# Perceiver layer in fp32 on one core: the score maxima of every second key tile are added by VectorE in place, not by TensorE

## The chip, the core and the metric

The kernel runs on one core of a Trainium2 chip. The metric is the device time of one execution in microseconds (us): the median of the runs, and one profiled execution beside them. Engines are named as in the profile: PE is TensorE, with PEld its weight loads; DVE is VectorE, ACT is ScalarE, POOL is GpSimd, SP is SyncE, which issues the DMAs.

## What is computed

One perceiver layer on x (256 rows of 1024) with a context of 4096 rows: cross-attention, self-attention and a feed-forward with adapters, each behind a layer norm and a residual. The change lies in the cross-attention alone. The reference there, cut to what matters:

```python
kv = concat([context, latents])                      # 4096 + 256 keys
q, k, v = latents @ Wq, kv @ Wk, kv @ Wv             # 32 heads, 8 key heads, 128 wide
q, k = rms_norm(q, q_norm_w), rms_norm(k, k_norm_w)
scores = einsum("bhgqd,bhkd->bhgqk", q, k) / sqrt(128)
probs = softmax(scores, axis=-1)
out = einsum("bhgqk,bhkd->bhgqd", probs, v) @ Wo
```

## The kernel before, in words

Keys, values and queries are projected first and stored. The function `cross_attention` (line 881) then works in 16 units of two heads (512 query columns: two heads by 256 rows), and each unit in 17 steps of two key tiles of 128 keys; n = 17 u + s numbers the steps. Scores stand with the keys on the partitions and the queries on the columns, one tile to one PSUM bank of 512 words; the score tiles go round banks 0 to 4, the output of a unit gathers in bank 5, and banks 6 and 7 are taken in turn by "slots", small products put beside the main work.

fp32 products are made from high and low parts, so a score tile takes three matmuls (`PASSES`, line 54). A softmax needs the maximum of each query. It is taken from a coarser product one unit ahead: 34 slots of a unit (kind "max", line 1014) hold scores of the next unit with the queries on the partitions, VectorE reduces each (`chunk_maximum`, line 1160), and at step 15 `spike_of` (lines 1166 and 1169) makes the negative maxima and a diagonal of them, `spike`. As the maxima vary along the columns of a score tile, a fourth matmul into each score tile, ones by the diagonal (line 1056), spreads and adds them.

TensorE's order in a step is written out by hand (lines 1091 to 1104): score tile 0, slot 0, score tile 1, slot 1, three matmuls that weigh the values with the first half of the probabilities of step n - 2, slot 2 where there is one, three more for the second half. `MAX_PLACES` (line 769) puts two maxima in a step, three in steps 6, 8 and 10, one in step 15, and none in step 16. Slot 2 of step 2 takes the column sums of the previous unit, slot 2 of step 4 spreads their inverses. A slot's product waits until the slot two before it has been used (line 1029).

Score tile 1 signals `s_s`. ScalarE then makes, for both tiles at once, the exponential in place in PSUM (line 1119), a plain copy to SBUF for the sums (line 1132), and the rounded high part (line 1139). Each of the three is one instruction, or two where the pair of banks is split over banks 4 and 0 (`pair_parts`, line 758). VectorE subtracts the high part for the low part (line 1193, `low_probs`). POOL adds the plain copies (line 997), and after step 6 splits the previous unit's output (lines 850 and 852), which SP stores.

VectorE's order in a step (lines 1216 to 1231) is: use slot 0, the low parts of step n - 1, use slot 1, use slot 2, and at some steps more: at step 1 it takes the unit's output (line 831), at step 2 it inverts the sums and makes a diagonal of them (lines 834 and 838), at step 4 it scales the output (line 844), at step 15 it makes the maxima diagonal. A score tile may be written once its bank has been read to the end: tile 1 of step n waits for the low parts of step n - 2 (line 1046).

The last unit has no maxima. There VectorE also makes the plain copy (line 1207, `last_copy`), right behind the low parts, and score tiles wait for it too (line 1047); at steps 3, 5, 7 and 9 ScalarE and VectorE split pieces of the output weights (lines 198 and 202). From step 8 on, TensorE puts products of the output projection behind the steps 8, 10, 13 and 15 (line 182); they need the outputs of earlier units, the last of which SP stores and loads again in this unit (lines 857 and 192).

Before unit 0 its 34 maxima are made alone (lines 1087 to 1089 and 1210 to 1214).

Of the kernel before, what the change touches and what calls it, by code (L numbers as in the profile page):

```python
# [26 lines left out]
ALU = mybir.AluOpType  # L27
# [3 lines left out]
P = 128  # L31
BANK = 512
# [732 lines left out]

MAX_CHUNKS = CTX // BANK
MAX_SLOTS = ROW_TILES * UNIT_HEADS * MAX_CHUNKS + 2
SUM_AT, SPREAD_AT = (2, 2), (4, 2)
MAX_PLACES = ([(s, place) for s in range(STEPS - 1) for place in range(3 if s in (6, 8, 10) else 2)])[:MAX_SLOTS]


def slot_numbers():

    slots = {}
    for u in range(UNITS):
        work = {}
        if u < UNITS - 1:  # L780
            work.update({at: ("max", k) for k, at in enumerate(MAX_PLACES)})
        if u > 0:
            work[SUM_AT] = ("sum", 0)
            work[SPREAD_AT] = ("spread", 0)
        for at in sorted(work):
            slots[(u, *at)] = (len(slots), *work[at])
    return slots
# [93 lines left out]
def cross_attention(core, shared, out, own, q_scratch, k_scratch, v_scratch, o_scratch):  # L881
# [2 lines left out]

    nc, ps = core.nc, core.psum
    O_BANK, AUX = Outputs.O_BANK, 6
    LAST = UNITS - 1
# [24 lines left out]
    s_used = core.sem("x_slots_used")  # L914
    s_max = core.sem("x_max")
    s_spike = core.sem("x_minus_max_diagonal")
    s_s = core.sem("x_scores")
    s_exp = core.sem("x_exp")
    s_copy = core.sem("x_probs_copied")
# [18 lines left out]
    with nc.Block() as block:  # L938
# [69 lines left out]
        @block.tensor  # L1008
        def _(eng):
            def maxima(u, k, bank):  # L1010

                for c, chunk, at in max_columns(k):
                    width = at.stop - at.start
                    mm = eng.matmul(ps[:, bank, at], queries[:, u % 3, 0, c * P:(c + 1) * P],  # L1014
                                    keysT_hi[u // 2 % 2][:, chunk * BANK:chunk * BANK + width], start=True, stop=True)
                return mm

            def wait_unit(u):
                eng.wait_ge(s_q[u % 3], 16 * (u // 3 + 1))
                if u % 2 == 0:  # L1020
                    eng.wait_ge(s_khi[u // 2 % 2], 16 * (u // 4 + 1))

            def beside(u, s, place):

                if (u, s, place) not in SLOTS:
                    return
                number, kind, k = SLOTS[(u, s, place)]
                bank = AUX + number % 2
                wait(eng, s_used, number - 1)
                if kind == "max":  # L1030
                    if k == 0:
                        wait_unit(u + 1)
                    mm = maxima(u + 1, k, bank)
                elif kind == "sum":
                    mm = outputs.sums(eng, u - 1, bank)
                else:
                    mm = outputs.spread(eng, u - 1, bank)
                mm.then_inc(s_slot, 1)

            def scores(u, s, t):  # L1040

                n = STEPS * u + s
                bank = (2 * n + t) % 5
                if n == 0:
                    eng.wait_ge(s_fmax, MAX_SLOTS)
                wait(eng, s_lo, n - 2 + t)
                wait(eng, s_lcopy, n - 2 + t - LAST_PAIR)
                if u % 2 == 0 and t == 0 and s in (0, EARLY):
                    eng.wait_ge(s_klo[s // EARLY], 16 * (u // 2 + 1))
                at = slice((2 * s + t) * P, (2 * s + t + 1) * P)  # L1050
                for i, (k, q) in enumerate(PASSES):
                    eng.matmul(ps[:, bank, :], (keysT_hi[u // 2 % 2], keysT_lo)[k][:, at], queries[:, u % 3, q, :],  # L1052
                               start=(i == 0), stop=False)
                if s == 0 and t == 0:
                    eng.wait_ge(s_spike, u + 1)
                mm = eng.matmul(ps[:, bank, :], ones_r[:, :], spike[:, u % 2, :, :].rearrange("p c n -> p (c n)"),  # L1056
                                start=False, stop=True)
                if t == 1:
                    mm.then_inc(s_s, 1)

            def weigh_values(n, t):

                u, s = n // STEPS, n % STEPS
                if t == 0:
                    eng.wait_ge(s_lo, n + 1)
                    if s == 0:
                        wait(eng, outputs.s_oc, u)
                    if u % 2 == 0 and s in (0, EARLY):
                        eng.wait_ge(s_v[s // EARLY], 16 * (u // 2 + 1))
                for i, (v, p) in enumerate(PASSES):  # L1070
                    mm = eng.matmul(ps[:, O_BANK, :], values[:, v, 2 * s + t, :], probs[p][:, n % 3, t, :],  # L1071
                                    start=(s == 0 and t == 0 and i == 0), stop=(s == STEPS - 1 and t == 1 and i == 2))
                if t == 1:
                    mm.then_inc(s_pv, 1)

            def project(t, c, g):
                if (t, c, g) == (0, 0, 0):
                    eng.wait_ge(s_used, len(SLOTS))
                if (t, c, g) == (1, 0, 0):
                    eng.wait_ge(s_lcopy, STEPS - 1)  # L1080
                eng.wait_ge(out.s_o[c], 16)
                eng.wait_ge(out.s_wlo, out.HEADS * c + g + 1)
                return out.product(eng, ps, c, t, g, (c, g) == (0, 0), False)

            eng.wait_ge(s_ones, 1)
            wait_unit(0)
            for k in range(MAX_SLOTS):
                wait(eng, s_fmax, k - 4)
                maxima(0, k, k % 5).then_inc(s_first, 1)

            for u in range(UNITS):
                for s in range(STEPS):
                    n = STEPS * u + s
                    scores(u, s, 0)
                    beside(u, s, 0)
                    scores(u, s, 1)
                    beside(u, s, 1)
                    if n >= 2:
                        weigh_values(n - 2, 0)
                    beside(u, s, 2)  # L1100
                    if n >= 2:
                        weigh_values(n - 2, 1)
                    if u == LAST and s in PRODUCT_AT:
                        project(0, *PRODUCT_AT[s])
            weigh_values(PAIRS - 2, 0)
            weigh_values(PAIRS - 2, 1)
            project(1, 0, 0)
            project(1, 0, 1).then_inc(out.s_mm, 1)
            project(1, 1, 0)
            weigh_values(PAIRS - 1, 0)  # L1110
            weigh_values(PAIRS - 1, 1)
            project(1, 1, 1).then_inc(out.s_mm, 1)

        @block.scalar
        def _(eng):
            def exponential(n):
                eng.wait_ge(s_s, n + 1)
                for banks, tiles in pair_parts(n):
                    ins = eng.activation(ps[:, banks, :], ps[:, banks, :], ACT.Exp)  # L1119
                ins.then_inc(s_exp, 1)  # L1120
# [34 lines left out]
        def _(eng):  # L1155
            def chunk_maximum(u, k, bank):
                columns = max_columns(k)
                c, chunk = columns[0][0:2]
                count = len(columns)
                return eng.tensor_reduce(peaks[:, u % 2, c:c + count, chunk],  # L1160
                                         ps[:, bank, :].rearrange("p (c n) -> p c n", c=count), AX.X, ALU.max)
# [10 lines left out]
            def use(u, s, place):  # L1172

                if (u, s, place) not in SLOTS:
                    return
                number, kind, k = SLOTS[(u, s, place)]
                bank = AUX + number % 2
                eng.wait_ge(s_slot, number + 1)
                if kind == "max":
                    ins = chunk_maximum(u + 1, k, bank)  # L1180
                elif kind == "sum":
                    ins = outputs.invert(eng, bank)
                else:
                    ins = outputs.norm(eng, u - 1, bank)
                ins.then_inc(s_used, 1)
                if kind == "sum":
                    eng.wait_ge(s_used, number + 1)
                    outputs.diagonal(eng)
# [10 lines left out]
            def last_copy(s):  # L1199
# [7 lines left out]
                    ins = eng.tensor_copy(target[:, tiles, :], ps[:, banks, :])  # L1207
                ins.then_inc(s_lcopy, 1)

            for k in range(MAX_SLOTS):  # L1210
                eng.wait_ge(s_first, k + 1)
                chunk_maximum(0, k, k % 5).then_inc(s_fmax, 1)
            eng.wait_ge(s_fmax, MAX_SLOTS)
            spike_of(0)

            for u in range(UNITS):
                for s in range(STEPS):
                    n = STEPS * u + s
                    use(u, s, 0)
                    if n > 0:  # L1220
                        low_probs(n - 1)
                    use(u, s, 1)
# [931 lines left out]
```

## Time and profile before

| what | us |
|---|---|
| median of 3 runs | 2262.28 |
| lowest and highest of them | 2260.88, 2268.5 |
| profiled execution, its own time | 2266.92 |
| span of the profiled execution | 2265.0 |
| cross-attention, first score to last of line 1056 | about 931 to 1955 |

The span runs from the first to the last instruction. In the timeline a row gives the start and the duration of one instruction, or of several of the same kind merged (x2); what stands in brackets is the engine's idle time before it and what ended that. Matmuls are pipelined, and a matmul's row lasts longer than the distance to the next one's start.

### The profile page before, as it was taken

What the parts mean: (1) busy time and instruction counts of PE and PEld (TensorE: products, weight loads), DVE (VectorE), ACT (ScalarE), POOL (GpSimd) and SP (SyncE); (2) the same over time, 40 slices, a digit from 0 to 9 for tenths busy, and PEclk for the clock granted to TensorE, in tenths of its full rate; (3) what the DMA queues carried; (4) which work ended last, traced back from release to release, by engine and by line L of the source; (5) the groups of instructions that cost most, each with busy time, mean ns of one, the idle gap of its engine ahead of it and who ended that gap; (6) DMA issues with size and microseconds to landing.
All of it is one profiled execution on the core that took longest, in us unless ns stands there. A gap on an engine that the chain in (4) does not pass through costs nothing. (4 is left out here: it accounts for less than half of the span.)

```text
span 2265.0 us, 26177 instructions
## 1 busy us (share of the span) xinstructions
PE 2173.0 (96%) x10022; PEld 1777.1 (78%) x10022; DVE 1192.2 (53%) x1514; ACT 1123.3 (50%) x1419; POOL 761.7 (34%) x364
## 2 busy tenths in 40 slices
PE   7999999999999988899999999999999998988789
PEld 5888888888888877688888888888888886766567
DVE  5322222222222256767667776666766767545654
ACT  4111111111111144488877778888787776432643
POOL 0100000000000001266666666666666666300000
PEclk9999999999999999899999999999999999999899
DMA  7343434343434377304021221304031221284232
GB/s 242 93 139 93 139 93 139 93 139 93 139 93 121 110 258 268 146 10 177 19 109 78 82 114 40 156 10 177 19 119 68 81 103 40 72 300 147 77 69 93
DMA packets 207609, 258.02 MB, mean 114 GB/s; under 512 B 24577, under 2 KB 166145, under 8 KB 200353
## 3 DMA queue, kind: packets, MB, share of 16 engines
q1 hardware_dynamic: 207520, 256.85, 34.1%
q8 instruction: 55, 0.90, 0.2%
q14 instruction: 34, 0.27, 0.0%
HBM read 167.69 MB, written 89.13 MB: 113 GB/s over the span
## 5 line engine op out<-in xcount | busy, mean ns | idle before, releaser
L997 POOL TENSOR_TENSOR probs_sums<-probs_sums,probs_copies 128x1024 f32<-128x1024 f32 x256 | 620.6, 2424 | 383.6 <-ACT probs_copies L1132 350.6
L1160 DVE TENSOR_REDUCE chunk_max<-psum 128x1 f32<-128x512 f32 (+1 forms) x544 | 366.1, 685 | 261.5 <-PE psum L1014 261.5
L1071 PE MATMUL psum<-probs_part,values 128*128 128x512 f32 x1632 | 434.6, 394 | 0.0
L1119 ACT ACTIVATE psum<-psum 128x1024 f32<-128x1024 f32 x326 | 277.6, 866 | 239.8 <-PE psum L1056 239.7
L426 PE MATMUL psum<-wk_part,key_rowsT_part 128*128 128x512 f32 x1632 | 382.1, 393 | 9.9 <-DVE wk_part L622 9.9
L426 PEld LDWEIGHTS psum<-wk_part,key_rowsT_part 128*128 128x128 f32 x1632 | 305.9, 189 | 72.6 <-issue 9.9
L1071 PEld LDWEIGHTS psum<-probs_part,values 128*128 128x128 f32 x1632 | 304.5, 188 | 68.0 <-issue 7.2
L1193 DVE TENSOR_TENSOR probs_part<-psum,probs_part 128x1024 fp32r<-128x1024 f32 x326 | 333.9, 1038 | 32.7 <-ACT probs_part L1139 32.6
L401 POOL TENSOR_TENSOR rms_small<-rms_small,minus_half 128x8 f32<-128x8 f32 x42 | 68.8, 1637 | 816.6 <-DVE rms_small L642 816.6
L1052 PE MATMUL psum<-queries,keysT_hi 128*128 128x512 f32 x1088 | 337.8, 392 | 4.4 <-DVE chunk_max L1160 2.2
L1139 ACT ACTIVATE probs_part<-psum 128x1024 fp32r<-128x1024 f32 x326 | 281.7, 885 | 0.4
L1132 ACT ACTIVATE probs_copies<-psum 128x1024 f32<-128x1024 f32 (+1 forms) x288 | 249.3, 883 | 7.7
L1052 PEld LDWEIGHTS psum<-queries,keysT_hi 128*128 128x128 f32 x1088 | 204.3, 189 | 47.7 <-issue 2.7
L1014 PE MATMUL psum<-keysT_hi,queries 128*128 128x512 f32 (+1 forms) x576 | 217.3, 394 | 5.3 <-ACT ones_f32r L1142 4.2
L1052 PE MATMUL psum<-queries,keysT_lo 128*128 128x512 f32 x544 | 212.8, 391 | 0.0
L1056 PE MATMUL psum<-minus_max_diagonal,ones_f32r 128*128 128x512 f32 x544 | 212.6, 391 | 0.0
L639 DVE TENSOR_REDUCE rms_small<-squares 128x8 f32<-128x1024 f32 x42 | 51.2, 1219 | 278.5 <-ACT squares L530 278.5
L530 ACT ACTIVATE squares<-psum 128x1024 f32<-128x1024 f32 x42 | 43.1, 1027 | 311.6 <-PE psum L426 296.1
L426 PE MATMUL psum<-wv_part_last,key_rowsT_part 128*128 128x512 f32 x816 | 191.7, 390 | 1.6 <-DVE wv_part_last L622 1.6
L426 PE MATMUL psum<-wv_part_first,key_rowsT_part 128*128 128x512 f32 x816 | 191.4, 390 | 0.8 <-DVE wv_part_first L622 0.8
L426 PEld LDWEIGHTS psum<-wv_part_last,key_rowsT_part 128*128 128x128 f32 x816 | 153.0, 188 | 34.5 <-DVE wv_part_last L622 2.9
L426 PEld LDWEIGHTS psum<-wv_part_first,key_rowsT_part 128*128 128x128 f32 x816 | 152.9, 188 | 33.8 <-DVE wv_part_first L622 2.3
(174 smaller groups left out, 2007.6 us busy)
## 6 DMA issues: line engine op xcount, KB each, us to landing
k_scratch<-q_part SPq DMA_DIRECT2D x68, 512.0 KB, 6.0
values<-v_scratch SPq DMA_DIRECT2D x8, 2304.0 KB, 8.6
v_scratch<-w_raw SPq DMA_DIRECT2D x34, 512.0 KB, 4.6
v_scratch<-v_out SPq DMA_DIRECT2D x34, 512.0 KB, 3.4
keysT_hi<-k_scratch SPq DMA_DIRECT2D x8, 2176.0 KB, 11.1
key_rows<-in_ctxT SPq DMA_DIRECT2D x32, 512.0 KB, 6.4
values<-v_scratch SPq DMA_DIRECT2D x8, 2048.0 KB, 9.1
wo_raw<-in_Wo SPq DMA_DIRECT2D x16, 1024.0 KB, 7.2
```

Source lines behind the costliest of these rows:

```text
L401: eng.tensor_tensor(small[:, 2, :], small[:, 1, :], core.minus_half[:, :], ALU.pow).then_inc(s_rms, 1)
L426: mm = eng.matmul(ps[:, bank + half, :], rowsT[s][:, par, k, :], piece(m, k)[:, half * BANK:(half + 1) * BANK], start=(k == 0 and n == 0), ...
L997: eng.tensor_tensor(sums[:, u % 2, :, :], sums[:, u % 2, :, :], copies[:, adds(u, s) % 2, :, :], ALU.add).then_inc(s_add, 1)
L1014: mm = eng.matmul(ps[:, bank, at], queries[:, u % 3, 0, c * P:(c + 1) * P], keysT_hi[u // 2 % 2][:, chunk * BANK:chunk * BANK + width], st ...
L1052: eng.matmul(ps[:, bank, :], (keysT_hi[u // 2 % 2], keysT_lo)[k][:, at], queries[:, u % 3, q, :], start=(i == 0), stop=False)
L1056: mm = eng.matmul(ps[:, bank, :], ones_r[:, :], spike[:, u % 2, :, :].rearrange("p c n -> p (c n)"), start=False, stop=True)
L1071: mm = eng.matmul(ps[:, O_BANK, :], values[:, v, 2 * s + t, :], probs[p][:, n % 3, t, :], start=(s == 0 and t == 0 and i == 0), stop=(s == ...
L1119: ins = eng.activation(ps[:, banks, :], ps[:, banks, :], ACT.Exp)
L1132: ins = eng.activation(target[:, tiles, :], ps[:, banks, :], ACT.Copy)
L1139: ins = eng.activation(probs[0][:, n % 3, tiles, :], ps[:, banks, :], ACT.Copy)
L1160: return eng.tensor_reduce(peaks[:, u % 2, c:c + count, chunk], ps[:, bank, :].rearrange("p (c n) -> p c n", c=count), AX.X, ALU.max)
L1193: ins = eng.tensor_tensor(probs[1][:, n % 3, tiles, :], ps[:, banks, :], probs[0][:, n % 3, tiles, :].bitcast(F32), ALU.subtract)
```

## The change

For the second key tile of each step the fourth matmul goes. In its place VectorE adds the negative maxima to the score bank, in place, by an operation `less_maxima` that stands between the use of slot 0 and the low parts of the step before; ScalarE's exponential waits for it (`s_less`) and no longer for `s_s`. The first tile keeps its matmul, now in the helper `spread_maxima`.

The rows that VectorE adds come from SBUF (`minus_rows`, two buffers of 128 x 512). They are filled once for each unit: in slot 2 of step 16 (`SHIFT_AT`) the helper spreads the next unit's diagonal into a slot bank, and VectorE copies the bank to SBUF (`take_maxima`). For unit 0 this is done ahead of the first step, in bank 5.

```diff
--- before.py
+++ after.py
@@ -765,7 +765,7 @@
 
 MAX_CHUNKS = CTX // BANK
 MAX_SLOTS = ROW_TILES * UNIT_HEADS * MAX_CHUNKS + 2
-SUM_AT, SPREAD_AT = (2, 2), (4, 2)
+SUM_AT, SPREAD_AT, SHIFT_AT = (2, 2), (4, 2), (STEPS - 1, 2)
 MAX_PLACES = ([(s, place) for s in range(STEPS - 1) for place in range(3 if s in (6, 8, 10) else 2)])[:MAX_SLOTS]
 
 
@@ -779,6 +779,8 @@
         work = {}
         if u < UNITS - 1:
             work.update({at: ("max", k) for k, at in enumerate(MAX_PLACES)})
+        if u < UNITS - 1:
+            work[SHIFT_AT] = ("shift", 0)
         if u > 0:
             work[SUM_AT] = ("sum", 0)
             work[SPREAD_AT] = ("spread", 0)
@@ -914,6 +917,10 @@
     s_used = core.sem("x_slots_used")
     s_max = core.sem("x_max")
     s_spike = core.sem("x_minus_max_diagonal")
+    s_mspread = core.sem("x_first_minus_max_spread")
+    s_mrows = core.sem("x_minus_max_rows")
+    s_less = core.sem("x_scores_less_max")
+    minus_rows = core.sbuf("minus_max_rows", [P, 2, BANK], stack=own)
     s_s = core.sem("x_scores")
     s_exp = core.sem("x_exp")
     s_copy = core.sem("x_probs_copied")
@@ -1031,6 +1038,9 @@
                     if k == 0:
                         wait_unit(u + 1)
                     mm = maxima(u + 1, k, bank)
+                elif kind == "shift":
+                    eng.wait_ge(s_spike, u + 2)
+                    mm = spread_maxima(u + 1, bank, True)
                 elif kind == "sum":
                     mm = outputs.sums(eng, u - 1, bank)
                 else:
@@ -1049,14 +1059,18 @@
                     eng.wait_ge(s_klo[s // EARLY], 16 * (u // 2 + 1))
                 at = slice((2 * s + t) * P, (2 * s + t + 1) * P)
                 for i, (k, q) in enumerate(PASSES):
-                    eng.matmul(ps[:, bank, :], (keysT_hi[u // 2 % 2], keysT_lo)[k][:, at], queries[:, u % 3, q, :],
-                               start=(i == 0), stop=False)
-                if s == 0 and t == 0:
-                    eng.wait_ge(s_spike, u + 1)
-                mm = eng.matmul(ps[:, bank, :], ones_r[:, :], spike[:, u % 2, :, :].rearrange("p c n -> p (c n)"),
-                                start=False, stop=True)
-                if t == 1:
+                    mm = eng.matmul(ps[:, bank, :], (keysT_hi[u // 2 % 2], keysT_lo)[k][:, at], queries[:, u % 3, q, :],
+                                    start=(i == 0), stop=(t == 1 and i == 2))
+                if t == 0:
+                    if s == 0:
+                        eng.wait_ge(s_spike, u + 1)
+                    spread_maxima(u, bank, False)
+                else:
                     mm.then_inc(s_s, 1)
+
+            def spread_maxima(u, bank, start):
+                return eng.matmul(ps[:, bank, :], ones_r[:, :], spike[:, u % 2, :, :].rearrange("p c n -> p (c n)"),
+                                  start=start, stop=True)
 
             def weigh_values(n, t):
 
@@ -1087,6 +1101,8 @@
             for k in range(MAX_SLOTS):
                 wait(eng, s_fmax, k - 4)
                 maxima(0, k, k % 5).then_inc(s_first, 1)
+            eng.wait_ge(s_spike, 1)
+            spread_maxima(0, O_BANK, True).then_inc(s_mspread, 1)
 
             for u in range(UNITS):
                 for s in range(STEPS):
@@ -1114,7 +1130,7 @@
         @block.scalar
         def _(eng):
             def exponential(n):
-                eng.wait_ge(s_s, n + 1)
+                eng.wait_ge(s_less, n + 1)
                 for banks, tiles in pair_parts(n):
                     ins = eng.activation(ps[:, banks, :], ps[:, banks, :], ACT.Exp)
                 ins.then_inc(s_exp, 1)
@@ -1178,6 +1194,8 @@
                 eng.wait_ge(s_slot, number + 1)
                 if kind == "max":
                     ins = chunk_maximum(u + 1, k, bank)
+                elif kind == "shift":
+                    ins = take_maxima(u + 1, bank)
                 elif kind == "sum":
                     ins = outputs.invert(eng, bank)
                 else:
@@ -1207,16 +1225,33 @@
                     ins = eng.tensor_copy(target[:, tiles, :], ps[:, banks, :])
                 ins.then_inc(s_lcopy, 1)
 
+            def take_maxima(u, bank):
+                return eng.tensor_copy(minus_rows[:, u % 2, :], ps[:, bank, :])
+
+            def less_maxima(u, s):
+                n = STEPS * u + s
+                bank = (2 * n + 1) % 5
+                eng.wait_ge(s_s, n + 1)
+                if s == 0:
+                    if u == 0:
+                        eng.wait_ge(s_mrows, 1)
+                    else:
+                        eng.wait_ge(s_used, SLOTS[(u - 1, *SHIFT_AT)][0] + 1)
+                eng.tensor_tensor(ps[:, bank, :], ps[:, bank, :], minus_rows[:, u % 2, :], ALU.add).then_inc(s_less, 1)
+
             for k in range(MAX_SLOTS):
                 eng.wait_ge(s_first, k + 1)
                 chunk_maximum(0, k, k % 5).then_inc(s_fmax, 1)
             eng.wait_ge(s_fmax, MAX_SLOTS)
             spike_of(0)
+            eng.wait_ge(s_mspread, 1)
+            take_maxima(0, O_BANK).then_inc(s_mrows, 1)
 
             for u in range(UNITS):
                 for s in range(STEPS):
                     n = STEPS * u + s
                     use(u, s, 0)
+                    less_maxima(u, s)
                     if n > 0:
                         low_probs(n - 1)
                     use(u, s, 1)
```

## Rows read from the trace of the kernel before

**Rows 1.** The page, part 1: busy us, share of the span, instructions.

```profile
PE 2173.0 (96%) x10022; PEld 1777.1 (78%) x10022; DVE 1192.2 (53%) x1514; ACT 1123.3 (50%) x1419; POOL 761.7 (34%) x364
```

**Rows 2.** Windows of cross-attention: busy us by engine, granted clock, DMA share.

```profile
1400.00:1464.00 64.00, 64.00 (x288) 52.83 (x287) 44.83 (x62) 51.18 (x62) 42.76 (x20) 1.00 0.41 157
...
1885.00:1957.00 72.00, 62.20 (x262) 50.10 (x261) 48.81 (x47) 36.90 (x43) 40.92 (x19) 0.93 0.15 52
```

**Rows 3.** Instructions of lines 1056 and 1169: count, ns min/median/max, first and last start.

```profile
L1056 PE MATMUL psum<-minus_max_diagonal,ones_f32r x544: 388/389/628, 931.9 to 1955.0; 128*128 128x512 f32 x182
...
L1169 DVE TENSOR_TENSOR minus_max_diagonal<-ident,minus_max x16: 691/693/693, 930.7 to 1878.7; 128x512 fp32r<-128x512 f32 x16
```

**Rows 4.** Timeline of one step with two maxima: start, duration in us, engine, line.

```profile
1449.02 0.61 PE L1052 MATMUL psum<-queries,keysT_hi 128*128 128x512 f32 x2
...
1449.93 0.39 PE L1014 MATMUL psum<-keysT_hi,queries 128*128 128x512 f32 x1
...
1450.36 0.69 DVE L1160 TENSOR_REDUCE chunk_max<-psum 128x1 f32<-128x512 f32 x1 [1.02 <-PE psum L1014]
...
1450.84 0.39 PE L1056 MATMUL psum<-minus_max_diagonal,ones_f32r 128*128 128x512 f32 x1
...
1450.96 1.21 DVE L1193 TENSOR_TENSOR probs_part<-psum,probs_part 128x1024 fp32r<-128x1024 f32 x1
...
1451.26 1.01 ACT L1119 ACTIVATE psum<-psum 128x1024 f32<-128x1024 f32 x1 [1.55 <-PE psum L1056]
...
1452.10 0.68 DVE L1160 TENSOR_REDUCE chunk_max<-psum 128x1 f32<-128x512 f32 x1
...
1452.65 0.62 PE L1052 MATMUL psum<-queries,keysT_hi 128*128 128x512 f32 x2
...
1453.22 1.02 ACT L1139 ACTIVATE probs_part<-psum 128x1024 fp32r<-128x1024 f32 x1
```

**Rows 5.** Groups by line and shape, 1080 to 2010 us: count | busy us, mean ns.

```profile
L1193 DVE TENSOR_TENSOR probs_part<-psum,probs_part 128x1024 fp32r<-128x1024 f32 x187 | 227.2, 1215 | 25.0 <-ACT probs_part L1139 24.9
...
L1193 DVE TENSOR_TENSOR probs_part<-psum,probs_part 128x512 fp32r<-128x512 f32 x92 | 58.8, 680 | 4.0 <-ACT probs_part L1139 3.9
...
L844 DVE TENSOR_TENSOR o_full<-psum,o_raw 128x512 f32<-128x512 f32 x14 | 9.6, 689 | 6.2 <-PE psum L826 6.2
...
L1119 ACT ACTIVATE psum<-psum 128x1024 f32<-128x1024 f32 x186 | 187.5, 1008 | 151.8 <-PE psum L1056 151.8
...
L1132 ACT ACTIVATE probs_copies<-psum 128x1024 f32<-128x1024 f32 x163 | 167.4, 1027 | 5.2
```

**Rows 6.** Timeline at the start of unit 0.

```profile
930.46 1.22 PE L1052 MATMUL psum<-queries,keysT_hi 128*128 128x512 f32 x2 [2.19 <-DVE chunk_max L1160]
...
930.67 0.69 DVE L1169 TENSOR_TENSOR minus_max_diagonal<-ident,minus_max 128x512 fp32r<-128x512 f32 x1
...
931.91 0.63 PE L1056 MATMUL psum<-minus_max_diagonal,ones_f32r 128*128 128x512 f32 x1
```

**Rows 7.** Timeline of the last unit.

```profile
1881.97 0.62 PE L1052 MATMUL psum<-queries,keysT_hi 128*128 128x512 f32 x2
...
1891.69 2.39 POOL L997 TENSOR_TENSOR probs_sums<-probs_sums,probs_copies 128x1024 f32<-128x1024 f32 x1 [4.95 <-DVE probs_copies L1207]
...
1892.02 2.62 DVE L838 TENSOR_TENSOR inverse_sums_diagonal<-ident,inverse_sums 128x512 f32<-128x512 f32 x1
...
1909.26 0.70 PE L1052 MATMUL psum<-queries,keysT_hi 128*128 128x512 f32 x2 [1.38 <-DVE probs_copies L1207]
...
1910.17 1.20 DVE L1207 COPY probs_copies<-psum 128x1024 f32<-128x1024 f32 x1
...
1922.82 2.47 PE L182 MATMUL psum<-wo_part,oT_parts 128*128 128x512 f32 x5 [7.88 <-issue]
```

**Rows 8.** Instructions of lines 838 and 1193: count, ns min/median/max.

```profile
L838 DVE TENSOR_TENSOR inverse_sums_diagonal<-ident,inverse_sums x16: 691/691/2621, 1003.9 to 1976.6; 128x512 f32<-128x512 f32 x16
...
L1193 DVE TENSOR_TENSOR probs_part<-psum,probs_part x326: 673/1214/1226, 937.7 to 1957.5; 128x1024 fp32r<-128x1024 f32 x109, 128x512 fp32r<-128x512 f32 x54
```

## Prediction

> **What bounds the kernel now.** I read the page's busy shares first: TensorE is at work for 96% of the span [rows 1]. A share over the whole span says little about one stage, so next come the windows: in 64 us of the cross-attention TensorE is busy for all 64, at full granted clock, with VectorE at 44.8 and ScalarE at 51.2; in the last unit it is busy for 62.2 of 72 at 0.93 [rows 2]. Then the lines: the product of ones with the maxima diagonal (line 1056) runs 544 times, two in each of 16 x 17 = 272 steps, and the diagonals (line 1169) start 948.0 us apart from the first to the last, which is 63.2 us for each of 15 units [rows 3]. Last, the timeline of one step [rows 4]: its first matmul starts at 1449.02, the next step's at 1452.65. That is 3.63 us for 16 products of 512 columns, so one product costs 0.227 us, whatever its own row lasts (0.39: they are pipelined). A unit has 17 x 14 + 34 = 272 of them, 61.7 us; the other 1.5 of the 63.2 go to the sums and the spreading of their inverses. TensorE waits for nothing in units 0 to 14, so a product taken out there is worth its 0.227 us as long as nothing else becomes late.
>
> **What goes, and what comes back.** In units 0 to 14 the second tile's product goes 255 times and a product for "shift" returns 15 times: 240 x 0.227 = 54.4 us less. A step with two maxima shrinks to 15 products, 3.40 us; steps 6, 8 and 10, with three, to 3.63; steps 15 and 16 have 14, 3.17.
>
> **The new operation** adds 128x512 f32 from PSUM and SBUF back into PSUM. No such VectorE row exists. From below: the low parts of one bank, PSUM and SBUF in and SBUF out, 0.680 us; from above: reading and writing one bank in turn, a second pass of 0.53 (1.215 less 0.680), so 1.22 [rows 5]. I take 0.69, line 844's price for PSUM and SBUF in, because ScalarE's exponential in place in PSUM (1.008) costs no more than its copy from PSUM out to SBUF (1.027) [rows 5]. VectorE's instructions overlap by some 0.09: the low parts of 1450.96 start while the maximum of 1450.36 still runs [rows 4]. So in its queue the operation takes 0.60, a maximum 0.60, low parts 1.13. The rule against this is in the Trainium skill, Advanced Engine Details and Errata, The Read-Write Bubble: memory latency is exposed between one VectorE instruction and the next. By it nothing would overlap, and a three-maxima step would need 0.69 x 4 + 1.21 = 3.97 us of VectorE against TensorE's 3.63; the overlap in the rows decides against it here.
>
> **Does VectorE keep up?** The new wait matters more than the length: the add waits for scores of step n, and the low parts of n-1, both maxima and all later VectorE work queue behind it. I count a step from its first matmul; a product's result reaches its reader 0.43 after its start (1449.93 to 1450.36, 1450.84 to 1451.26) [rows 4]. First maximum: product 5 starts at 0.91, used 1.34 to 1.94. Scores: product 8 starts at 1.59, the add runs 2.02 to 2.71, low parts 2.62 to 3.83, second maximum 3.75 to 4.35. The next first maximum is ready at 3.40 + 1.34 = 4.74: 0.39 us free. Low parts of n-1 are needed by the second score tile of step n+1 at 3.40 + 1.13 = 4.53: 0.65 free. ScalarE starts the exponential at 2.76 and ends the high parts 2.98 later (1451.26 to 1454.24 in the rows), at 5.74, before the low parts of n want them at 6.02; for a pair split over banks some 0.2 later, just in time. Three-maxima steps push VectorE to 4.95, and their next maximum is ready at 4.97: no room left, so I charge 2 us over all units for small stalls. Output copy (step 1), inversion (2) and norm (4) lie beside the longer TensorE steps or take the 0.39. The shift product in step 16 waits for the diagonal, done 4.7 after step 15 starts; TensorE gets there at 5.4. Its copy by VectorE (0.69) lies in a step without maxima. No DMA is issued or moved; SP waits on the same score counts, which merely come earlier.
>
> **Where it costs: start and last unit.** Before unit 0 the diagonal is now waited for ahead of the scores: they started at 930.46, beside the diagonal of 930.67 to 931.36 [rows 6]. Now the spreading product starts at about 931.4 and the scores one slow product later (0.48: three from 930.46 to 931.91): 1.4 us more.
>
> In the last unit VectorE also makes the plain copy of the probabilities, behind the low parts, and the second score tile waits for both. The loop becomes add 0.60, low 1.13, copy 1.21, signal 0.06, two product pitches 0.46, result 0.43: 3.89 us a step, where TensorE needs 13 x 0.227 = 2.95 and before needed 3.17. That it was near its limit already shows at 1909.26, 1.38 us of waiting for that copy [rows 7]. Until step 8 the end is set otherwise: the plain copy of pair 6 (done 1911.38) releases POOL's add, then the split of the previous output, its store and reload, and TensorE starts projecting at 1922.82 after 7.88 idle, 11.4 behind the copy [rows 7]. From the unit's first matmul (1881.97) to that copy took 29.4. Now: first add 4.74 after the start, one turn to 8.63; the inversion's diagonal beside POOL's add (2.62, as now, rows 7) holds the next add until 14.3; add, low, copy and a weight split (0.60, 1.2, 1.2, 1.2, one after the other) until 18.5; a turn to 22.45; the same four to 26.5; a turn to 30.35; add, low, copy to 33.3. That is 3.9 later. Behind the projection's start, adds of steps 9 to 16 come four turns of 3.89 and three of 19 products (4.31) apart, 28.5, against 4 x 3.17 + 3 x 4.53 = 26.3 now: 2.2 later. 6.1 us more (bounds: 3.9 less, if steps follow TensorE at one product less each; 13 more at the dear add).
>
> **Sum**: -54.4 + 2 + 1.4 + 6.1 = -44.9. The profiled execution took 2266.9 (span 2265.0), 4.6 above the median, so 2222 there and 2217 on the median's scale.
>
> **Rivals.** *VectorE becomes the bound* (slower): the in-place add runs at half rate, 1.22 us, 1.13 in the queue. A unit is then 34 x 0.60 + 17 x 1.14 (split pairs included) + 3.6 of small work (five of 0.60, two of 0.2, signals) + 17 x 1.13 = 62.6, with waits in steps 15 and 16 about 63.0: TensorE's saving shrinks to 3 us in all, the last unit's eleven VectorE-bound steps lose 6 more on top of 6.1, and the start 2: some 11 slower, 2273. It decides from about 1.18 us on; up to 0.98 TensorE stays the bound. For it: no row of VectorE writing PSUM. Against: ScalarE's in-place rows. 6%.
> *The diagonal falls into POOL's add*: 691 is line 838's median, 2621 its longest [rows 8], and that one began 0.33 behind a POOL add [rows 7]. By the new order it starts 2.56 behind VectorE's add of step 2 (0.60, 1.13, 0.60, 0.23), and POOL's add 2.9 (0.69, exponential 1.04, copy 1.03, signals): 0.3 of margin, in each of 14 units. Where it is lost, VectorE slips about 2.7, 0.65 + 0.39 of which is free, and TensorE waits 1.8: 25 us, 2242. The Trainium skill says the same in SBUF — State Buffer, Who interferes with whom: two SBUF inputs on VectorE contend with GpSimd's reads, and whoever issues first blocks the other; the 2621 agrees. The add itself has one SBUF input like the low parts, none of which exceeds 1226 ns [rows 8]. 11%.
> *No overlap between VectorE instructions*, and an add of 0.8: a two-maxima step takes 0.69 x 2 + 1.21 + 0.80 = 3.39 of 3.40, a three-maxima step 4.08 of 3.63. The three of them fall 1.35 behind and nothing is paid back; less the 0.4 or so that the low parts can be late, 1 us a unit, 15 more, 2232. 10%.
> *The last unit costs nothing*: its steps follow TensorE, 3.9 less in place of 6.1 more, 2207. 5%.
> That the change does not do what it says would show as 16 products a step and no gain, about 2263; the code leaves little room, 2%.
>
> **Numbers.** The forecast has the remaining 66%. The range 2205 to 2245 takes in all but the dear add and no change. About 0.3% (7 us) is what a measurement here can tell from none. Faster 0.91 (forecast, collision, no overlap, cheap end), same 0.04 (2% no change, and an add around 1.15), slower 0.05.
>
> **What would show it.** Units of about 59.6 us between diagonals; line 1056's count down from 544 to 288; an in-place row near 0.69 on VectorE; windows still full on TensorE in units 0 to 14. Wrong if that row exceeds 0.98, if TensorE waits for VectorE's low parts in ordinary steps, or if line 838 rows reach 2.6 in many units. The last unit should be about 6 us longer, with waits on the plain copy.

## The result and the profile after

The changed kernel takes 2228.09 us (median of 4 runs, 2225.11 to 2229.09), the kernel before 2265.39 beside it: a ratio of 0.9831, with an interval of 0.9817 to 0.9845. That is 37.3 us faster. The forecast was 44.9 faster, in a range of 2205 to 2245; its 2217 was counted from the median of 2262.28 known then, and from 2265.39 the same difference gives 2220.5.

First the busy shares and one window of the cross-attention, as in [rows 1, 2] (busy us of PE, PEld, DVE, ACT and POOL, then the granted clock):

```profile
PE 2123.5 (95%) x9766; PEld 1724.8 (77%) x9766; DVE 1377.3 (62%) x1802; ACT 1123.3 (50%) x1419; POOL 761.7 (34%) x364
```

```profile
1400.00:1464.00 64.00, 64.00 (x286) 52.36 (x285) 59.56 (x84) 54.27 (x68) 44.76 (x21) 1.00 0.30 122
```

TensorE is still busy for all of the 64 us. VectorE has gone from 44.83 to 59.56: it is now the second-fullest engine. The lines that answer to [rows 3, 8], and the new one, L1240 (count, ns min/median/max, first and last start; then who waited for L1240):

```profile
L1072 PE MATMUL psum<-minus_max_diagonal,ones_f32r x288: 388/389/797, 933.9 to 1916.0; 128*128 128x512 f32 x144
...
L1185 DVE TENSOR_TENSOR minus_max_diagonal<-ident,minus_max x16: 691/692/693, 933.2 to 1834.8; 128x512 fp32r<-128x512 f32 x16
...
L1240 DVE TENSOR_TENSOR psum<-psum,minus_max_rows x272: 686/700/700, 938.2 to 1917.1; 128x512 f32<-128x512 f32 x136
...
  ACT psum L1135: 199.7, 256
...
L840 DVE TENSOR_TENSOR inverse_sums_diagonal<-ident,inverse_sums x16: 693/693/2906, 1005.4 to 1939.1; 128x512 f32<-128x512 f32 x16
```

The product with the maxima diagonal runs 288 times instead of 544, and the in-place add takes 0.700 us. ScalarE's exponential waits for it 256 times. The first and the last diagonal now stand 901.6 us apart, 60.1 for a unit instead of 63.2 (59.6 were forecast). The diagonals of inverse sums (line 840 here, 838 before) keep 0.69 as their median; one is long, as before.

One step with two maxima, as in [rows 4]:

```profile
1402.23 0.62 PE L1062 MATMUL psum<-queries,keysT_hi 128*128 128x512 f32 x2
...
1403.14 0.39 PE L1021 MATMUL psum<-keysT_hi,queries 128*128 128x512 f32 x1
...
1403.57 0.69 DVE L1176 TENSOR_REDUCE chunk_max<-psum 128x1 f32<-128x512 f32 x1 [0.30 <-PE psum L1021]
...
1404.25 0.70 DVE L1240 TENSOR_TENSOR psum<-psum,minus_max_rows 128x512 f32<-128x512 f32 x1
...
1404.85 1.22 DVE L1211 TENSOR_TENSOR probs_part<-psum,probs_part 128x1024 fp32r<-128x1024 f32 x1
1404.98 1.07 ACT L1135 ACTIVATE psum<-psum 128x512 f32<-128x512 f32 x2 [0.42 <-DVE psum L1240]
...
1405.63 0.62 PE L1062 MATMUL psum<-queries,keysT_hi 128*128 128x512 f32 x2
...
1405.98 0.68 DVE L1176 TENSOR_REDUCE chunk_max<-psum 128x1 f32<-128x512 f32 x1
```

It starts at 1402.23, and the next at 1405.63: 3.40 us. Counted from the first matmul, the first maximum starts at 1.34, the add at 2.02, the low parts at 2.62, the exponential at 2.75 and the second maximum at 3.75. The step after begins its own first maximum when its slot is ready, and VectorE waits 0.3 us for it. The add, which waits for scores, starts just as the first maximum ends (1404.26). The low parts and the second maximum each start some 0.1 before the instruction ahead of them ends (the add at 1404.95, the low parts at 1406.07).

The step behind one with three maxima, and the start of the next. Of the three maxima merged in one row, the first two belong to the step before, which starts at 1437.69:

```profile
1441.32 0.61 PE L1062 MATMUL psum<-queries,keysT_hi 128*128 128x512 f32 x2
1441.44 1.97 DVE L1176 TENSOR_REDUCE chunk_max<-psum 128x1 f32<-128x512 f32 x3
...
1442.18 0.19 PEld L1021 LDWEIGHTS psum<-keysT_hi,queries 128*128 128x128 f32 x1 [0.21 <-DVE chunk_max L1176]
1442.23 0.46 PE L1021 MATMUL psum<-keysT_hi,queries 128*128 128x512 f32 x1
...
1444.81 0.62 PE L1062 MATMUL psum<-queries,keysT_hi 128*128 128x512 f32 x2
```

Three maxima run in a row from 1441.44 to 1443.41. A slot waits for the slot two before it. Behind a step with two maxima that is the step's first one, long done; behind a step with three it is the second, the first of this row, which has just ended when the weight load of line 1021 starts at 1442.18, 0.21 late. So the step of 1441.32 takes 1444.81 - 1441.32 = 3.49 instead of 3.40. The waits from 1080 to 1960 us, which is from step 7 of unit 2 on, show how often (who waits, for whom, us in total, times, longest):

```profile
PEld psum L1021 <- DVE chunk_max L1176: 8.9, 39, 0.3
PE psum L1062 <- DVE probs_copies L1225: 8.8, 8, 2.8
...
PE psum L1085 <- DVE probs_part L1211: 0.6, 1, 0.6
```

The first of these is that slot: 39 times here, three in each of units 2 to 14, and 45 times from unit 0 on. The second lies in the last unit alone: a score tile waits for the plain copy that VectorE makes there. The third is one wait for low parts, at the end of the last unit; in an ordinary step no product waits for them.

The start of unit 0, for [rows 6], and the last unit, for [rows 7]:

```profile
933.18 0.69 DVE L1185 TENSOR_TENSOR minus_max_diagonal<-ident,minus_max 128x512 fp32r<-128x512 f32 x1
...
933.92 0.80 PE L1072 MATMUL psum<-minus_max_diagonal,ones_f32r 128*128 128x512 f32 x1 [3.15 <-DVE minus_max_diagonal L1185]
...
934.52 1.05 PE L1062 MATMUL psum<-queries,keysT_hi 128*128 128x512 f32 x2
```

```profile
1837.13 0.61 PE L1062 MATMUL psum<-queries,keysT_hi 128*128 128x512 f32 x2
...
1869.99 1.22 DVE L1225 COPY probs_copies<-psum 128x1024 f32<-128x1024 f32 x1
...
1881.98 2.90 PE L182 MATMUL psum<-wo_part,oT_parts 128*128 128x512 f32 x6 [8.30 <-issue]
...
1896.28 0.70 DVE L1240 TENSOR_TENSOR psum<-psum,minus_max_rows 128x512 f32<-128x512 f32 x1 [1.38 <-PE psum L1062]
...
1899.38 0.70 PE L1062 MATMUL psum<-queries,keysT_hi 128*128 128x512 f32 x2 [0.87 <-DVE probs_copies L1225]
...
1900.35 0.70 DVE L1240 TENSOR_TENSOR psum<-psum,minus_max_rows 128x512 f32<-128x512 f32 x1 [1.12 <-PE psum L1062]
...
1925.95 1.52 PE L182 MATMUL psum<-wo_part,oT_parts 128*128 128x512 f32 x6
```

The scores start 1.34 us behind the diagonal's start, where before they started 0.21 ahead of it: 1.55 later. In the last unit the first matmul stands at 1837.13; the plain copy of pair 6 ends at 1871.21, 34.1 behind it (33.3 worked out), the projection starts at 1881.98, 10.8 behind the copy (11.4 before), and its last product of the cross-attention ends at 1927.47. From one kernel to the other, by these marks:

| stretch | before, us | after, us | difference | forecast |
|---|---|---|---|---|
| span's start to first diagonal of maxima | 930.67 | 933.18 | +2.5 | 0 |
| first diagonal to first score (before: 0.21 ahead) | -0.21 | 1.34 | +1.55 | +1.4 |
| first score to last unit (15 units) | 951.51 | 902.61 | -48.9 | -52.4 |
| last unit to projection | 40.85 | 44.85 | +4.0 | +3.9 |
| projection to its last product in the cross-attention | 42.05 | 45.49 | +3.4 | +2.2 |
| behind it | 300.13 | 299.73 | -0.4 | 0 |

The sum is -37.8, which is the difference of the two spans (2265.0 and 2227.2).

### The profile page after: what moved, and what is told of

The parts are those of the page before. It is cut to its first block and busy times, and to the rows that moved or that the text cites. A ratio compares the mean times of both kernels' runs of the same rounds, so it can differ in the third digit from the quotient of the medians.

```text
span 2227.2 us, 25984 instructions
## 1 busy us (share of the span) xinstructions
PE 2123.5 (95%) x9766; PEld 1724.8 (77%) x9766; DVE 1377.3 (62%) x1802; ACT 1123.3 (50%) x1419; POOL 761.7 (34%) x364
## 5 line engine op out<-in xcount | busy, mean ns | idle before, releaser
L1240 DVE TENSOR_TENSOR psum<-psum,minus_max_rows 128x512 f32<-128x512 f32 x272 | 190.2, 699 | 29.2 <-PE psum L1062 29.1
```

The lines of the kernel that those rows point to most:

```text
L1240: eng.tensor_tensor(ps[:, bank, :], ps[:, bank, :], minus_rows[:, u % 2, :], ALU.add).then_inc(s_less, 1)
```

## The experiments

Each ran beside the kernel before on the same chip; that kernel took 2265.52 us beside the first four and 2264.51 beside the rest. Times are medians; ratios are to the kernel before.

**The changed kernel again.** Nothing is edited.

> The changed kernel once more, beside the variants. Theory A (TensorE's removed products are the gain; small stalls and the last unit take some back; the first maxima came 2.5 us later in its profile for reasons that lie ahead of the change): about 38 to 40 us below the kernel before, and the first diagonal of maxima again within 3 us of 930.7. Theory B (the change itself delays the start by those 2.5 us): the first diagonal again at 933 or later.

2226.87 us, ratio 0.9834 (0.9818 to 0.9849). The first diagonal stands at 930.9 here, beside 930.7 in the kernel before and 933.2 in the first profile of the changed one. The 2.5 us ahead of the change are thus not its own: theory A. In the ten profiles of this case the first diagonal stands anywhere from 929.1 to 934.3, so differences of a few us are read from marks behind it. From the first score to the last unit this second profile takes 902.7 us, beside 902.6: that measure repeats to 0.1. The run is the reference for the others, 38.6 below the kernel before.

**The last unit as before.**

```diff
-                                    start=(i == 0), stop=(t == 1 and i == 2))
+                                    start=(i == 0), stop=(t == 1 and u < LAST and i == 2))
...
                 else:
+                    if u == LAST:
+                        mm = spread_maxima(u, bank, False)
                     mm.then_inc(s_s, 1)
...
-                    less_maxima(u, s)
+                    if u < LAST:
+                        less_maxima(u, s)
```

The exponential of the last unit waits for `s_s` again, and unit 14 makes no shift slot.

> In the last unit TensorE adds the maxima to both tiles again; units 0 to 14 as changed. Theory A (VectorE's add lengthens the last unit's loop of add, low part, plain copy): the last unit falls back from 90.3 to 82.9 us, 7.4 us below the changed kernel, about 2220. Theory B (the last unit is set by the store and reload of the outputs and by the slow clock behind it, not by the add): under 2 us.

2219.03 us, ratio 0.9799 (0.9783 to 0.9814): 7.8 below the run of the changed kernel. The timeline of its last unit:

```profile
1834.15 0.62 PE L1062 MATMUL psum<-queries,keysT_hi 128*128 128x512 f32 x2
...
1875.04 2.90 PE L182 MATMUL psum<-wo_part,oT_parts 128*128 128x512 f32 x6 [7.77 <-issue]
...
1915.28 1.52 PE L182 MATMUL psum<-wo_part,oT_parts 128*128 128x512 f32 x6
```

From the first matmul to the projection's start it takes 40.9 us (before 40.85), and 41.8 from there to the end of the last product (before 42.05). So the 7.4 us were the add's, in a loop where VectorE also makes the plain copy, and the rival by which the last unit costs nothing is out.

**The second maximum first in steps 6, 8 and 10.**

```diff
                     less_maxima(u, s)
+                    if s in (6, 8, 10):
+                        use(u, s, 1)
                     if n > 0:
                         low_probs(n - 1)
-                    use(u, s, 1)
+                    if s not in (6, 8, 10):
+                        use(u, s, 1)
```

> In steps 6, 8 and 10 VectorE uses the second maximum ahead of the low parts. Theory A (the slot of the next step waits for the second maximum's bank, 0.07 to 0.15 us after each three-maxima step): steps 7, 9 and 11 fall from 3.47 to 3.55 to 3.40, some 4 us below the changed kernel in all. Theory B (VectorE's total time in these steps is what lacks, in whatever order): the wait moves to the low parts, within 1 us of the changed kernel.

2223.53 us, ratio 0.9816 (0.9803 to 0.983): 3.3 below. The runs of the changed kernel spread over 9 us (2222.54 to 2231.61), so the trace decides. The first score of unit 0 and of the last unit in its timeline:

```profile
934.07 1.05 PE L1062 MATMUL psum<-queries,keysT_hi 128*128 128x512 f32 x2
...
1832.25 0.62 PE L1062 MATMUL psum<-queries,keysT_hi 128*128 128x512 f32 x2
```

Units 0 to 14 take 898.2 us, 4.4 less than in the changed kernel (902.6). The 45 steps behind a three-maxima step took 3.47 to 3.60 and now take 3.40 to 3.45, and of the 45 waits of line 1021's weight loads for a maximum none is left. The same VectorE work in another order removes the wait: it was the slot bank's reuse, not VectorE's total time.

**Both mends.** The two edits together.

> Both edits together. Theory A: the two add up, 11 us below the changed kernel, about 2216. Theory B: 2 us or less.

2211.71 us, ratio 0.9763 (0.975 to 0.9776), 15 below the run of the changed kernel and 53.8 below the kernel before; the spans differ by 10.8 (2213.2 and 2224.0). Counted from the first diagonal to the end of the span, the single edits gave 7.5 and 3.9 and the two together give 10.8, so by the profiles they add up; the medians, with 7.8 and 3.3 against 15, agree with that only within their spread. This version is faster than both kernels.

**No add.** VectorE's add of the second tile's maxima is left out in every step, so these scores are not lowered:

```diff
-                eng.wait_ge(s_less, n + 1)
+                eng.wait_ge(s_s, n + 1)
...
-                    less_maxima(u, s)
```

> VectorE's add is left out: the second tile of each pair keeps scores without their maxima subtracted, and ScalarE starts on TensorE's signal; TensorE's products and the rest stay as changed. Theory A (the add lies beside TensorE but for small stalls and the last unit): 3 to 5 us less in units 0 to 14, about 10 in the last, 2211 to 2214 in all. Theory B (the add or its wait costs TensorE something in ordinary steps too): 2200 or less.

2211.71 us, ratio 0.9766 (0.9749 to 0.9782): 52.8 below the kernel before, 14.2 more than the changed kernel's 38.6. The same two rows of its timeline:

```profile
935.02 1.05 PE L1062 MATMUL psum<-queries,keysT_hi 128*128 128x512 f32 x2
...
1831.98 0.62 PE L1062 MATMUL psum<-queries,keysT_hi 128*128 128x512 f32 x2
```

Units 0 to 14 take 897.0 us, 5.6 less than with the add; most of the rest is the last unit, which takes 80.4 instead of 90.3. Against the mended order the add costs them only 898.2 - 897.0 = 1.2 us in all: 255 adds of 0.70 us, 178 us of VectorE, lie beside TensorE.

**Both tiles on VectorE.** TensorE adds the maxima to neither tile:

```diff
...
-                if t == 0:
-                    if s == 0:
-                        eng.wait_ge(s_spike, u + 1)
-                    spread_maxima(u, bank, False)
-                else:
+                if t == 1:
                     mm.then_inc(s_s, 1)
...
-                eng.tensor_tensor(ps[:, bank, :], ps[:, bank, :], minus_rows[:, u % 2, :], ALU.add).then_inc(s_less, 1)
+                for banks, tiles in pair_parts(n):
+                    count = tiles.stop - tiles.start
+                    ins = eng.tensor_tensor(ps[:, banks, :], ps[:, banks, :],
+                                            minus_rows[:, u % 2, :].unsqueeze(1).broadcast_to([P, count, BANK]), ALU.add)
+                ins.then_inc(s_less, 1)
```

> VectorE adds the maxima to both tiles, 128x1024 in one instruction (two where the pair is split), and TensorE to none. Theory A (VectorE's queue becomes the bound once its work of a unit passes TensorE's): 34 x 0.60 + 17 x 1.14 + 17 x 1.14 + 3.8 = 63.0 us a unit where the changed kernel has 60.2, and 6 more in the last unit: some 48 above the changed kernel, about 2275. Theory B (TensorE stays the bound): 17 products fewer in each unit, 58 to 62 below, about 2167.

2287.07 us, ratio 1.0096 (1.0079 to 1.0113): slower than either kernel. A window, and the add's row:

```profile
1400.00:1464.00 64.00, 61.31 (x254) 45.27 (x254) 63.68 (x82) 51.15 (x61) 42.26 (x19) 1.00 0.40 156
```

```profile
L1238 DVE TENSOR_TENSOR psum<-psum,minus_max_rows 128x1024 f32<-128x1024 f32 x171 | 209.6, 1226 | 2.4 <-PE psum L1062 2.1
```

VectorE is busy for 63.68 of 64 us and TensorE is not full any more. Units 1 to 14 take 63.7 us each (diagonals at 991.3 and 1883.2), 63.0 by the queue sum of theory A. The bound that the prediction named as its slower rival exists, and one more half-microsecond of VectorE in each step reaches it. The time is 60 above the changed kernel where 48 were expected: 0.7 a unit, in 14 units, is 10 of the 12 that the sum missed; the other 2 are not traced.

**The late diagonal, and its control.** In units 1 to 14 a spare maximum is put ahead of the diagonal of inverse sums or, in the control, behind it:

```diff
                     eng.wait_ge(s_used, number + 1)
+                    if 0 < u < LAST:
+                        eng.tensor_reduce(scratch[:, 0:1], minus_rows[:, u % 2, :], AX.X, ALU.max)
                     outputs.diagonal(eng)
```

> A maximum over 512 elements of SBUF (0.6 us of VectorE, its result unused) is put ahead of the diagonal of inverse sums in step 2 of units 1 to 14, so that the diagonal starts behind POOL's add and not 0.3 ahead of it. Theory A (two SBUF inputs make VectorE wait for the whole POOL add): line 838's rows go from 0.69 to 2 or more, VectorE slips about 2.7 us, TensorE waits some 1.8 in each of 14 units: 25 above the changed kernel, about 2252. Theory B (the 2.6 to 2.9 us of the last unit had another cause): within 3 us of the control.

> The same spare maximum behind the diagonal: the same VectorE work, the diagonal where it was. Both theories: 0 to 4 us above the changed kernel, about 2229; the difference to the late diagonal is the collision alone.

Late: 2249.13 us, ratio 0.9933 (0.9916 to 0.9949). Control: 2224.14, 0.9818 (0.9802 to 0.9834), no slower than the changed kernel. The collision alone costs 25 us. The timeline of one of them, and line 840 in both:

```profile
1434.40 0.69 DVE L1208 TENSOR_REDUCE spare_max<-minus_max_rows 128x1 f32<-128x512 f32 x1
...
1434.68 2.40 POOL L1005 TENSOR_TENSOR probs_sums<-probs_sums,probs_copies 128x1024 f32<-128x1024 f32 x1 [1.02 <-ACT probs_copies L1149]
...
1435.01 2.61 DVE L840 TENSOR_TENSOR inverse_sums_diagonal<-ident,inverse_sums 128x512 f32<-128x512 f32 x1
...
1437.54 0.68 DVE L1177 TENSOR_REDUCE chunk_max<-psum 128x1 f32<-128x512 f32 x1
```

```profile
L840 DVE TENSOR_TENSOR inverse_sums_diagonal<-ident,inverse_sums x16: 692/2676/2899, 1001.7 to 1958.8; 128x512 f32<-128x512 f32 x16
```

```profile
L840 DVE TENSOR_TENSOR inverse_sums_diagonal<-ident,inverse_sums x16: 691/691/2891, 1006.5 to 1940.8; 128x512 f32<-128x512 f32 x16
```

POOL's add starts at 1434.68 and ends at 1437.08; the diagonal of 1435.01 ends at 1437.62, 0.54 behind it, and lasts 2.61 instead of 0.69. The median goes from 0.69 to 2.68. In the changed kernel the order is the other one, by little:

```profile
1427.03 0.69 DVE L840 TENSOR_TENSOR inverse_sums_diagonal<-ident,inverse_sums 128x512 f32<-128x512 f32 x1
...
1427.30 2.69 POOL L1004 TENSOR_TENSOR probs_sums<-probs_sums,probs_copies 128x1024 f32<-128x1024 f32 x1 [1.02 <-ACT probs_copies L1148]
```

The diagonal leads POOL's add by 0.27 us, and POOL gives way: 2.69 instead of 2.40. Over the 14 units the lead is 0.27 to 0.46, and in the kernel before it was 0.23 to 0.36: the change did not make it smaller. The Trainium skill, SBUF — State Buffer, Who interferes with whom, tells this of a VectorE instruction with two SBUF inputs and GpSimd's reads, and that whoever issues first blocks the other. These runs agree in both orders, with 2.68 and 0.69.

## Why the prediction came out as it did

**A removed product is worth its pitch.** Right. There are 240 products fewer in 15 units, and an ordinary step went from 3.63 to 3.40 us, as worked out. Without the add the 15 units fall by 951.5 - 897.0 = 54.5 us, beside 54.4 in the sum.

**The in-place add costs 0.69 and hides.** Right: 0.700, 1.226 for two banks. The half-rate rival fell with its first term. The rival without overlap fell too: the add of 1404.25 ends at 1404.95, 0.1 behind the start of the low parts, where the Trainium skill (Advanced Engine Details and Errata, The Read-Write Bubble) would have the next one wait; measured here, it does not wait to the end of the record.

**Small stalls, 2 us.** This term was mis-sized: the units lost 5.5 us (54.4 less 48.9). The prediction saw that the three-maxima steps leave no room (4.95 against 4.97), but looked at VectorE's next instruction. The wait that comes first is TensorE's: the next slot's weights are loaded only when the second maximum's bank is free, and the step behind each of the 45 loses some 0.1 (3.49 above, 3.47 to 3.60 in all). The change of order took away 4.4 us in the trace. About 0.5 more lies in the first three steps of unit 0, which shrank by 0.14 us instead of the 0.68 of their three products: they took 11.21 before and 11.07 after. TensorE waits there for the first low parts, 0.24 us before and 1.27 after; from the first score to the first exponential it takes 4.25 before and 4.38 after, and from there to the end of the low parts 4.24 and 4.25. That chain through the engines sets most of their length; only the 2.72 and 2.44 behind it follow TensorE's products.

**The start, 1.4 us.** Right: 1.55.

**The last unit, 6.1 us.** The mechanism was right, and the size 1.3 short. The turn of add, low parts and copy takes 4.07 us (1896.28 to 1900.35 in the adds of steps 11 and 12), not 3.89: TensorE resumes 0.14 behind the copy's end and not 0.06, and its two products then take 0.53, not 0.46. With four such turns behind the projection's start that is 0.7; the other 0.6 is not broken down. The trace of the kernel before could have given both sizes: its copy in front of the 1909.26 of [rows 7] ended at 1909.11, 0.15 ahead, and two products later it was 1909.80. For the two products the prediction had taken the pitch of a TensorE that runs without a break.

**The rest.** 2.5 us of the profile's shortfall lie ahead of the change and did not come back in the second run, where the change gave 38.6. Of the 44.9 forecast, 3.5 are then missing from the units, 1.3 from the last unit and 0.15 from the start; the 1.4 left is about what two medians of the changed kernel differ by (2228.09 and 2226.87).

**The collision of the diagonal with POOL** did not happen, at a margin of 0.27 us or more (forecast 0.3), and its price was about right: 25 us by the medians; 22.7 by the first and last diagonal of maxima (924.8 us apart in the late kernel, 902.1 in the control), 1.6 a unit where 1.8 was worked out. The prediction's own terms, 2.7 less 0.65 and 0.39, give 1.7 and not 1.8. Its four shares for a faster kernel add up to 0.92, not to the 0.91 that it wrote.

## What to carry to other kernels

Work moved from a full engine to one with room is worth the full engine's pitch, not the length of the row, and only as long as the receiving engine's queue, counted with the waits that the new instruction brings into it, ends each step ahead of the next need. Count that per kind of step: one with an extra instruction, or a stage where the receiving engine has other duties, decides how much comes back. Where one engine has little spare time, the order of its instructions within a step can be worth as much as their lengths, since buffers come free by order: here 4.4 of the 5.6 us that the add cost units 0 to 14 came back by order alone.

## What was not expected of the hardware

An add in place in a PSUM bank costs VectorE nearly the same as an instruction of that size out to SBUF: 0.700 us for 512 elements and 1.226 for 1024, beside 0.680 and 1.215 for the low parts [rows 5]. And VectorE's add with one SBUF input never grew beyond 0.700 though POOL was busy for 44.76 of 64 us, while the diagonal with two took 2.6 to 2.8 us in all 14 units once it came second.
